# Two decay rows computed by GpSimd's power function instead of ScalarE's exponential

## The chip, the cores and the metric

The kernel runs on one core of one Trainium2 chip. The metric is the device time of one execution in microseconds (us), the lower the better. It is the median of several executions; for the kernel before these are 1487.79, 1488.18 and 1490.1 us.

## The reference

Two transformer layers run one after the other on x of 2048 tokens by 128 features, float32. Each layer is an attention with 16 heads of 8 features and then a mixture of experts; silu(c) times a matrix gives the shifts, scales and gates around both. What the change touches is the second layer's attention, in which every score is multiplied by a decay that falls with the distance of the two tokens:

```python
# layer 0
h = _layernorm(x) * (1 + ca) + sa
scores = einsum('bihd,bjhd->bhij', q, k) / sqrt(8) + bias[clip(i - j + 128, 0, 256)]
x = x + ga * (softmax(scores) @ v @ W_out + b_out)
x = x + gb * (mean of 2 shared experts + top 2 of 8 experts)(layernorm(x) * (1 + cb) + sb)
# layer 1
idx = jnp.arange(S, dtype=jnp.float32)
decay = jnp.exp(-LAMBDA_DECAY * TIME_STEP * jnp.abs(idx[:, None] - idx[None, :]))   # 0.01 * 0.01
scores = scores * decay[None, None, :, :]
attn = jax.nn.softmax(scores, axis=-1)
x = x + ga * (attn @ v @ Wo)
x = x + gb * layernorm(spiking mixture of experts(layernorm(x) * (1 + cb) + sb))
```

## The kernel before, in words

Each of the five engines has its own instruction stream, written out by hand; semaphores (`wait_ge`, `then_inc`) order them. The stages are: a prologue (loads, modulation, layer norm, projections; until about 60 us), the first attention, the first mixture of experts, the second attention, the second mixture of experts.

**Attention.** It is cut into 16 blocks (4 chunks of 512 queries by 4 groups of 4 heads). Each block has 16 tiles of 128 keys with 4 heads, so 64 items of 128 x 512 scores. Three items make a slot. For a slot TensorE forms the scores (line 1313) into one of two sets of PSUM banks, ScalarE exponentiates 1536 columns into the ring `pr` of 5 slots (line 1007), and three slots later TensorE multiplies with the values (line 1333). In the first attention the tiles near the diagonal need the relative bias, which VectorE multiplies into `pr` (line 1996, both inputs in SBUF) before the value product may run. ScalarE may fill a ring slot again only when the value product that read it is done (`av_done`).

Between the slots lie helper steps, whose slots a planner (`Plan`) fixed by a count of VectorE's work. For the first attention these are above all query and key units: TensorE makes a product (L1227 for queries, L1235 for keys), VectorE adds a bias from PSUM into `yb` (L1813, L1824), casts `yb` to `hib` (L1712, SBUF to SBUF), and forms the remainder from `hib` and `yb` (L1709, two SBUF inputs). At the end of each block VectorE copies the accumulators into `ot` (L2009). It waits there for `gates_ready`, since GpSimd uses `ot` as scratch in `gates()`.

**GpSimd** makes constants in the prologue (iota and masks, among them the two rows `dup[:, 0, :]` and `dup[:, 1, :]`, each 0, 1, ... 511 in all partitions, lines 773 and 774), then five casts `hib` (L795) and four products `vlo` (L800), then a few constants that end with `zrow` (L819), and then waits for the flag and for the end of the first block's biased tiles. After that come `gates()` (L826 to L836, with `gates_ready` at L834 and `xb_ready` at L836), `fold0()` and `weights1()`, each behind a further block.

**The decay** is factored: exp(-a|i-j|) is the product of a row for queries and one for keys. `dup[:, 0, :]` holds exp(-a i) and `dup[:, 1, :]` exp(a i) for i below 512, with a = 0.0001. ScalarE makes them in the prologue (L1034, L1035) and counts `decays` up. VectorE waits for both counts (L2167) before it prepares `dtri` (L2168), a correction for the diagonal tiles, which ScalarE exponentiates at L1037. The rows are read only in the second layer, by `weighted` (L1732), 64 times.

Of the kernel before, what the change touches and what calls it, by code (L numbers as in the profile page):

```python
# [7 lines left out]
P = 128  # L8
# [5 lines left out]
CW = 512  # L14
# [39 lines left out]
DECAY = 0.01 * 0.01  # L54
# [14 lines left out]
ALU = mybir.AluOpType  # L69
ACT = mybir.ActivationFunctionType  # L70
# [178 lines left out]
def adaln_two_layers(nc, t, out):  # L249

    with ExitStack() as ctx:
        names = set()

        def sb(name, shape, dt=F32, scope=ctx):
            return scope.enter_context(nc.sbuf_tensor("sb_" + name, shape, dt))

        def sem(name):
            assert name not in names
            names.add(name)
            return ctx.enter_context(nc.semaphore(name))  # L260
# [37 lines left out]
        iota_p = sb("iota_p", [PARTS * E1, 4])  # L298
        sel8 = sb("sel8", [PARTS * E1, E1])
        dup = sb("dup", [P, 2, CW])  # L300
        dtri = sb("dtri", [P, P])
        marks = sb("marks", [1, 16])

# [148 lines left out]
        decays = sem("decays")  # L452
# [292 lines left out]
        def _(pool):  # L745
            g = nc.gpsimd
            self_n = [0]

            def link(ins):
                self_n[0] += 1  # L750
                ins.then_inc(pool_self, 1)
                pool.wait_ge(pool_self, self_n[0])
# [65 lines left out]
            iota(iota_b[:], [[1, BLOCKS[0][1]]], 0, 0)  # L818
            g.memset(zrow[:], 0.0).then_inc(plan_consts, 1)  # L819

            def gates():

                pool.wait_ge(rows_ready, 1)
                rv = rows[:].rearrange("p a b d -> p (a b) d")
                rowsgn = ot[:].rearrange("p (a d) -> p a d", a=4)
                link(g.tensor_scalar(rowsgn, rv, 0.0, 2.0, ALU.is_ge, ALU.mult))  # L826
                link(g.tensor_scalar(rowsgn, rowsgn, -1.0, None, ALU.add))
                link(g.tensor_tensor(rv, rv, rowsgn, ALU.mult))
                link(g.tensor_scalar(rv, rv, 0.25, None, ALU.max))
                link(g.tensor_tensor(rv, rv, rowsgn, ALU.mult))  # L830
                pool.wait_ge(ld_out0, 16 * 2)
                link(g.tensor_tensor(wout0[:], wout0[:], rows[:, 0, 0, :], ALU.mult))
                link(g.tensor_tensor(borow[:], borow[:], rows[:, 0, 0, :], ALU.mult))
                g.memset(marks[0:1, 2:3], 0.0).then_inc(gates_ready, 1)  # L834
                pool.wait_ge(xn_ready, NC)
                g.tensor_tensor(x[:], x[:], borow[:].unsqueeze(1).to_broadcast([P, NT, D]), ALU.add).then_inc(xb_ready, 1)  # L836
# [21 lines left out]
            def fast0():  # L858
                pool.wait_ge(fixed[0], fixes_until(NT))
                gates()  # L860
                pool.wait_ge(fixed[0], fixes_until(2 * NT))
                fold0()
                pool.wait_ge(fixed[0], fixes_until(3 * NT))
                weights1()

            def general0():
                gates()
                fold0()
                weights1()
# [72 lines left out]
        def _(act):  # L942
            a_ = nc.scalar
# [87 lines left out]
            a_.activation(cexp[:], ccol[:], ACT.Exp, scale=-1.0).then_inc(silu_exp, 1)  # L1031

            act.wait_ge(consts, 1)
            a_.activation(dup[:, 0, :], dup[:, 0, :], ACT.Exp, scale=-DECAY).then_inc(decays, 1)  # L1034
            a_.activation(dup[:, 1, :], dup[:, 1, :], ACT.Exp, scale=DECAY).then_inc(decays, 1)  # L1035
            act.wait_ge(decays, 3)
            a_.activation(dtri[:], dtri[:], ACT.Exp, scale=2 * DECAY).then_inc(decays, 1)  # L1037
            act.wait_ge(mod_done, 1)
            ln_out(0, 0, 0, 5)
# [74 lines left out]
            for n in range(NC * E1):  # L1114
                if n + E1 < NC * E1:
                    relu1(n + E1)
                c, e = divmod(n, E1)
# [9 lines left out]
        def _(pe):  # L1127
# [102 lines left out]
            def key_unit(L, step, w):  # L1230
                _, g, c = step
                aux_free(L, step, w)
                cols = slice(CW * c, CW * (c + 1))
                if L == 0:
                    ins = mm(bank(w.bank[step]), wst[:, 1, P * g:P * (g + 1)], hT[:, cols], start=True, stop=True)  # L1235
                else:
                    ins = mm(bank(w.bank[step]), wupst[:, P * g:P * (g + 1)], lat[:, cols], start=True, stop=True)
                ins.then_inc(w.psum, 1)
# [414 lines left out]
        def _(dve):  # L1653
# [3 lines left out]
            def link(ins):  # L1657
                self_n[0] += 1
                ins.then_inc(dve_self, 1)
                dve.wait_ge(dve_self, self_n[0])  # L1660
# [67 lines left out]
            def weighted(L, u, v_, c, src):  # L1728

                sign = v_ ^ u  # L1730
                far = DECAY * (CW * c - S // 2)
                return v.scalar_tensor_tensor(yb[:], src, float(np.exp(far if sign else -far)), dup[:, sign, :],  # L1732
                                              ALU.mult, ALU.mult)

            def key_version1(g, c, src):

                cols = slice(CW * c, CW * (c + 1))
                link(weighted(1, 1, 0, c, src))
                split(keys(0, g)[:, cols], 1).then_inc(k_ready[1], 1)
                dve.wait_ge(k_ready[1], 2 * (NC * g + c) + 1)  # L1740

            def key_version2(g, c, src, read):
                cols = slice(CW * c, CW * (c + 1))
                weighted(1, 1, 1, c, src).then_inc(read[0], 1)
                dve.wait_ge(*read)
                split(keys(1, g)[:, cols], 1).then_inc(k_ready[1], 1)
                dve.wait_ge(k_ready[1], 2 * (NC * g + c) + 2)

            def query_version1(b, src):
                c = b // NG  # L1750
                link(weighted(1, 0, 0, c, src))
                split(qst[:, b % 2, 0, :], 0).then_inc(q_ready[1], 1)
                dve.wait_ge(q_ready[1], 2 * b + 1)
# [64 lines left out]
            def key_unit(L, step, w):  # L1818
                _, g, c = step
                wait_use(step, w)  # L1820
                if L == 1:
                    key_version1(g, c, bank(w.bank[step]))
                    return
                v.tensor_scalar(yb[:], bank(w.bank[step]), bst[:, 1, g:g + 1], None, ALU.add).then_inc(w.read, 1)  # L1824
                dve.wait_ge(w.read, w.use[step] + 1)
                split(kst[:, g, CW * c:CW * (c + 1)], 1).then_inc(k_ready[0], 1)
                dve.wait_ge(k_ready[0], NC * g + c + 1)
# [14 lines left out]
            def ln_step(L, step):  # L1842
                _, c, j = step
                lo, hi = TC * c, TC * (c + 1)
                if j == 0:
                    moments(lambda k: x[:, k, :], lo, hi)
                    rsqrt_guess(lo, hi)
                elif j == 1:
                    for _ in range(3):
                        rsqrt_newton(lo, hi)  # L1850
                else:
                    ln_rows(L, 1, c)
# [311 lines left out]
            link(v.tensor_tensor(silu[:], cexp[:], ccol[:], ALU.mult))  # L2164
            v.tensor_copy(silub[:], silu[:].unsqueeze(2).to_broadcast([P, 2, P])).then_inc(silu_done, 1)
            dve.wait_ge(consts, 1)
            dve.wait_ge(decays, 2)  # L2167
            v.tensor_scalar(dtri[:], dtri[:], 0.0, None, ALU.min).then_inc(decays, 1)  # L2168
            dve.wait_ge(ld_x[0], 16)
            ln(0, 0, 0)  # L2170
# [185 lines left out]
            for n in range(NC * E1):  # L2356
                weigh1(n)
                c, e = divmod(n + 1, E1)
# [23 lines left out]
```

## Time and profile before

| | |
|---|---|
| median of 3 | 1488.18 us |
| profiled execution, device time | 1486.01 us |
| its span, first to last instruction | 1484.3 us |
| busy: TensorE matmul / ScalarE / VectorE / GpSimd | 87% / 73% / 41% / 10% |
| mean granted clock of TensorE | 0.935 of full speed |

The span is shorter than the execution by 1.7 us, which lie around it. In the profile PE is TensorE (PEld its weight loads), ACT is ScalarE, DVE VectorE, POOL GpSimd and SP SyncE; SPq is the DMA queue of SP. L1007 is line 1007 of the kernel. Busy shares are averages over stages with different limits.

### The profile page before, as it was taken

Reading aid. Unit: us, or ns where it says so; the run is one execution under the profiler, and the core shown is the slowest. Engines: PE = TensorE matmul, PEld = TensorE weight load, DVE = VectorE, ACT = ScalarE, POOL = GpSimd, SP = SyncE. Lnnn points to the kernel's source line nnn. Section 1 sums busy time; section 2 is a strip of 40 time slices with the busy share of each in tenths; the row PEclk is TensorE's granted clock in tenths of the full one; section 3 lists DMA queues with packets and bytes.
Section 4 is the critical chain, followed back from the end, with each engine's and each line's share of the span. In section 5 each row is a group of like instructions: output and inputs, shape, how many; then the busy total and the mean of one; then the engine's idle time right before and its main releaser. Section 6 shows DMA issues by size and latency. Waiting matters only on the chain.

```text
span 1484.3 us, 21235 instructions
## 1 busy us (share of the span) xinstructions
PE 1293.2 (87%) x8454; PEld 471.9 (32%) x8459; DVE 615.0 (41%) x1533; ACT 1078.9 (73%) x1006; POOL 148.8 (10%) x163
## 2 busy tenths in 40 slices
PE   5799999999999978888876788999999999978996
PEld 4222222232222217775453222222222222223232
DVE  6545453444345334221634566243242243224236
ACT  2499989999999974443321678999989999963131
POOL 2241000000000702561400000000000000000000
PEclk9799999999999998999987799999999999988588
DMA  2123212112421326881101000000000000000000
GB/s 64 43 76 104 59 58 57 58 58 76 136 70 47 118 79 194 275 266 56 29 1 33 0 1 0 1 2 1 1 1 1 1 1 1 1 1 2 0 0 28
DMA packets 67316, 74.26 MB, mean 50 GB/s; under 512 B 12928, under 2 KB 58715, under 8 KB 67212
## 3 DMA queue, kind: packets, MB, share of 16 engines
q1 hardware_dynamic: 58540, 44.43, 9.9%
q0 software_dynamic: 8672, 28.41, 6.0%
q8 instruction: 69, 1.13, 0.3%
q14 instruction: 35, 0.29, 0.1%
HBM read 63.55 MB, written 13.48 MB: 52 GB/s over the span
## 4 chain that ended last, share of the span: by engine, by line
PE 58%; ACT 15%; issue 13%; DVE 13%; DMA 1%; SPq 0%; DVEq 0%; POOL 0%; ACTq 0%; POOLq 0%
PE ps L1333 19%; ACT sb_pr L1007 13%; PE ps L1313 11%; PE ps L1472 3%; PE ps L1480 3%; PE ps L1588 2%; PE ps L1504 2%; PE ps L1227 2%; PE ps L1490 2%; DVE sb_pr L1996 2%; DVE sb_yb L1732 2%; PE ps L1609 1%; DVE ps L2003 1%; PE ps L1235 1%; DVE sb_hib L1712 1%
## 5 line engine op out<-in xcount | busy, mean ns | idle before, releaser
L1007 ACT ACTIVATE sb_pr<-ps 128x1536 f32<-128x1536 f32 (+1 forms) x684 | 934.3, 1500 | 61.3 <-PE ps L1313 52.8
L1333 PE MATMUL ps<-sb_pr,sb_vh 128*9 128x512 f32 x3072 | 409.7, 606 | 1.5 <-DVE sb_pr L1996 1.3
L1313 PE MATMUL ps<-sb_qst,sb_kst 32*128 32x512 f32 (+3 forms) x1664 | 275.6, 480 | 37.3 <-ACT sb_pr L1007 27.5
L1313 PEld LDWEIGHTS ps<-sb_qst,sb_kst 32*128 32x128 f32 x1664 | 109.6, 185 | 390.8 <-ACT sb_pr L1007 348.2
L1996 DVE TENSOR_TENSOR sb_pr<-sb_pr,sb_tb 128x1024 f32<-128x1024 f32 (+7 forms) x108 | 111.1, 1063 | 78.9 <-ACT sb_pr L1007 77.6
L1333 PE MATMUL ps<-sb_pr,sb_vlo 128*9 128x512 f32 x1024 | 135.8, 603 | 2.6 <-DVE sb_pr L1996 2.4
L1313 PE MATMUL ps<-sb_qst,sb_kB 32*128 32x512 f32 (+3 forms) x576 | 103.9, 470 | 22.9 <-ACT sb_pr L1007 22.4
L2003 DVE TENSOR_TENSOR ps<-ps,sb_dtri 128x384 f32<-128x384 f32 (+2 forms) x128 | 52.1, 430 | 114.6 <-PE ps L1313 114.6
L1058 ACT ACTIVATE sb_hb<-ps,sb_wring 128x128 f32<-128x128 f32 x184 | 52.5, 369 | 59.7 <-PE ps L1472 59.7
L1313 PEld LDWEIGHTS ps<-sb_qst,sb_kB 32*128 32x128 f32 x576 | 41.2, 186 | 154.5 <-ACT sb_pr L1007 138.2
L2009 DVE COPY sb_ot<-ps 128x512 f32<-128x512 f32 x32 | 22.1, 690 | 157.1 <-PE ps L1333 157.1
L1333 PEld LDWEIGHTS ps<-sb_pr,sb_vh 128*9 128x9 f32 x3072 | 45.8, 89 | 98.2 <-issue 85.6
L1732 DVE SCALAR_TENSOR_TENSOR sb_yb<-ps,sb_dup 128x512 f32<-128x512 f32 x64 | 44.2, 691 | 61.7 <-PE ps L1227 53.3
L882 POOL DMA_INDIRECT hs<-sb_xall,sb_slots x32 | 34.3, 1071 | 344.0 <-DVE sb_slots L1982 334.6
L1472 PE MATMUL ps<-sb_hTb,sb_wring 128*128 128x128 f32 x368 | 51.5, 284 | 18.3 <-issue 15.5
L1110 ACT ACTIVATE sb_rbuf<-ps 128x512 f32<-128x512 f32 x32 | 19.1, 597 | 57.1 <-PE ps L1588 43.8
L888 POOL DMA_INDIRECT sb_wring<-wcat,sb_wix x46 | 45.0, 978 | 88.7 <-PE ps L1480 82.3
L1472 PEld LDWEIGHTS ps<-sb_hTb,sb_wring 128*128 128x128 f32 x368 | 46.0, 196 | 21.7 <-issue 19.0
L1480 PE MATMUL ps<-sb_wring,sb_hb 128*128 128x128 f32 x368 | 48.7, 275 | 0.5 <-ACT sb_hb L1058 0.5
L2252 DVE TENSOR_TENSOR sb_ysb<-ps,sb_rows 128x128 f32<-128x128 f32 x46 | 13.4, 291 | 79.7 <-PE ps L1480 77.0
L1588 PE MATMUL ps<-sb_contT,sb_w 65*128 65x512 f32 x64 | 45.8, 824 | 0.0
L2331 DVE TENSOR_TENSOR sb_hbuf<-sb_rbuf,ps 128x512 f32<-128x512 f32 x32 | 21.8, 686 | 57.6 <-PE ps L1596 46.1
(308 smaller groups left out, 1119.9 us busy)
## 6 DMA issues: line engine op xcount, KB each, us to landing
sb_tb<-relrows SPq DMA_DIRECT2D x32, 768.0 KB
wcat<-in_L_ffn_W_dram SPq DMA_DIRECT2D x16, 256.0 KB, 7.1
hs<-sb_zrow SPq DMA_DIRECT2D x1, 2944.0 KB, 16.0
ys<-sb_ysb SPq DMA_DIRECT2D x46, 64.0 KB
sb_hsb<-hs SPq DMA_DIRECT2D x10, 256.0 KB, 5.7
sb_x<-in_L_attn_x_dram SPq DMA_DIRECT2D x4, 256.0 KB, 5.3
sb_w<-in_L_ffn_sW_dram SPq DMA_DIRECT2D x4, 256.0 KB
out_dram<-sb_fo SPq DMA_DIRECT2D x4, 256.0 KB, 2.3
```

Source lines behind the costliest of these rows:

```text
L882: g.indirect_dma_start(hs, bass.IndirectOffsetOnAxis(ap=slots[:, a, k:k + 1], axis=0), xall[:, k, :], None)\
L888: g.indirect_dma_start(wring[:, b % RW, :], None, wcat, bass.IndirectOffsetOnAxis(ap=wix[:, b:b + 1], axis=0))\
L1007: a_.activation(probs(L, lo, hi), ps[:, b:b + hi - lo, :], ACT.Exp).then_inc(exp_done[L], 1)
L1058: a_.activation(hb[:, b % HB, P * k:P * (k + 1)], ps[:, b % 3, P * k:P * (k + 1)], ACT.Gelu, bias=wring[:, b % RW, 2 * HID0 + k:2 * HID0 + ...
L1313: last = mm(ps[:, n % (SL * SLOTS), lo:hi], keys(v, g)[part, P * kb:P * (kb + 1)], qst[part, b % 2, v, lo:hi], start=True, stop=True)
L1333: last = mm(ps[32 * h:32 * h + VM, 6 + b % 2, :], v_[:, kb, GH * g + h, 0:VM], probs(L, GH * t + h, GH * t + h + 1)[:, 0, :], start=(kb == ...
L1472: mm(ps[:, b % 3, P * k:P * (k + 1)], wring[:, b % RW, P * k:P * (k + 1)], hTb[:, q % 2, P * i:P * (i + 1)], start=True, stop=True).then_i ...
L1480: last = mm(ps[:, 3 + b % 2, 0:P], hb[:, b % HB, P * k:P * (k + 1)], wring[:, b % RW, HID0 + D * k:HID0 + D * (k + 1)], start=(k == 0), st ...
L1588: mm(bank(n % 2), w11[:, HID1 * e:HID1 * (e + 1)], contT[:, CW * c:CW * (c + 1)], start=True, stop=True).then_inc(hh_psum, 1)
L1732: return v.scalar_tensor_tensor(yb[:], src, float(np.exp(far if sign else -far)), dup[:, sign, :], ALU.mult, ALU.mult)
L1996: v.tensor_tensor(p_, p_, e_[:, :, P * a:P * (a + n)], ALU.mult).then_inc(fixed[0], 1)
L2003: v.tensor_tensor(s_, s_, dtri[:].unsqueeze(1).to_broadcast([P, hi - lo, P]), ALU.mult)\
```

## The change

ScalarE's two activations on `dup` are gone, and with them VectorE's wait for them. GpSimd, behind `zrow` and ahead of its wait for the first attention's flag, writes e into a new column `euler`, multiplies each `dup` row in place by -a or +a, and replaces it by e to that power, with `euler` broadcast over the 512 columns as the base. ScalarE's wait ahead of `dtri` counts to 1 instead of 3, and VectorE waits for all four counts where it first uses a row of chunk 0 (`c == 0`).

```diff
@@ -298,6 +298,7 @@
         dup = sb("dup", [P, 2, CW])
+        euler = sb("euler", [P, 1])
         dtri = sb("dtri", [P, P])
@@ -818,6 +819,12 @@
             iota(iota_b[:], [[1, BLOCKS[0][1]]], 0, 0)
             g.memset(zrow[:], 0.0).then_inc(plan_consts, 1)
 
+            link(g.memset(euler[:], float(np.e)))
+            for sign in range(2):
+                link(g.tensor_scalar(dup[:, sign, :], dup[:, sign, :], (-DECAY, DECAY)[sign], None, ALU.mult))
+                g.tensor_tensor(dup[:, sign, :], euler[:, 0:1].to_broadcast([P, CW]), dup[:, sign, :], ALU.pow)\
+                 .then_inc(decays, 1)
+
             def gates():
@@ -1031,9 +1038,7 @@
             act.wait_ge(consts, 1)
-            a_.activation(dup[:, 0, :], dup[:, 0, :], ACT.Exp, scale=-DECAY).then_inc(decays, 1)
-            a_.activation(dup[:, 1, :], dup[:, 1, :], ACT.Exp, scale=DECAY).then_inc(decays, 1)
-            act.wait_ge(decays, 3)
+            act.wait_ge(decays, 1)
             a_.activation(dtri[:], dtri[:], ACT.Exp, scale=2 * DECAY).then_inc(decays, 1)
@@ -1729,6 +1734,8 @@
                 far = DECAY * (CW * c - S // 2)
+                if c == 0:
+                    dve.wait_ge(decays, 4)
                 return v.scalar_tensor_tensor(yb[:], src, float(np.exp(far if sign else -far)), dup[:, sign, :],
                                               ALU.mult, ALU.mult)
@@ -2164,7 +2171,6 @@
             dve.wait_ge(consts, 1)
-            dve.wait_ge(decays, 2)
             v.tensor_scalar(dtri[:], dtri[:], 0.0, None, ALU.min).then_inc(decays, 1)
```

## Rows read from the trace of the kernel before

**Rows 1.** The page: the span, busy time by engine, the costliest group.
```profile
span 1484.3 us, 21235 instructions
PE 1293.2 (87%) x8454; PEld 471.9 (32%) x8459; DVE 615.0 (41%) x1533; ACT 1078.9 (73%) x1006; POOL 148.8 (10%) x163
...
L1007 ACT ACTIVATE sb_pr<-ps 128x1536 f32<-128x1536 f32 (+1 forms) x684 | 934.3, 1500 | 61.3 <-PE ps L1313 52.8
```
**Rows 2.** Timeline, prologue: start, us, engine, line, operation [idle before, releaser].
```profile
4.30 0.63 ACT L1034 ACTIVATE sb_dup<-sb_dup 128x512 f32<-128x512 f32 x1 [0.37 <-POOL sb_dtri L755]
...
4.83 0.61 ACT L1035 ACTIVATE sb_dup<-sb_dup 128x512 f32<-128x512 f32 x1
...
5.55 0.23 DVE L2168 TENSOR_SCALAR sb_dtri<-sb_dtri 128x128 f32<-128x128 f32 x1 [0.54 <-ACT sb_dup L1035]
...
7.57 5.25 PE L1420 MATMUL ps<-sb_silu,sb_wmod 128*128 128x1 f32 x24 [7.57 <-DMA sb_wmod<-in_L_wmod_dram]
...
16.16 0.78 ACT L952 ACTIVATE sb_hT<-ps,sb_mod 128x512 f32<-128x512 f32 x1 [10.04 <-DVE sb_bqs L2182]
```
**Rows 3.** Chain that ended last, in order of time: start, us, what; its first transfer.
```profile
2.74 4.69 DMA sb_wmod<-in_L_wmod_dram
```
**Rows 4.** Timeline of GpSimd, from its last constant to the end of gates().
```profile
57.91 0.21 POOL L819 MEMSET sb_zrow<- 128x128 f32 x1
78.03 1.94 POOL L826 TENSOR_SCALAR sb_ot<-sb_rows 128x512 f32<-128x512 f32 x1 [19.92 <-DVE sb_pr L1996]
80.06 1.51 POOL L827 TENSOR_SCALAR sb_ot<-sb_ot 128x512 f32<-128x512 f32 x1
81.65 1.29 POOL L828 TENSOR_TENSOR sb_rows<-sb_rows,sb_ot 128x512 f32<-128x512 f32 x1
...
87.42 0.09 POOL L834 MEMSET sb_marks<- 1x1 f32 x1
87.48 4.57 POOL L836 TENSOR_TENSOR sb_x<-sb_x,sb_borow 128x2048 f32<-128x2048 f32 x1
```
**Rows 5.** Timeline of VectorE, start of the first attention until 114 us.
```profile
64.16 0.75 DVE L1813 TENSOR_SCALAR sb_yb<-ps,sb_bst 128x512 f32<-128x512 f32 x1 [2.89 <-PE ps L1227]
64.95 0.43 DVE L1712 CAST sb_hib<-sb_yb 128x512 fp32r<-128x512 f32 x1
...
69.19 4.56 DVE L1996 TENSOR_TENSOR sb_pr<-sb_pr,sb_tb 128x1024 f32<-128x1024 f32 x3
...
90.73 1.60 DVE L1712 CAST sb_hib<-sb_yb 128x512 fp32r<-128x512 f32 x1
...
103.50 0.68 DVE L2009 COPY sb_ot<-ps 128x512 f32<-128x512 f32 x1
...
111.71 1.65 DVE L1712 CAST sb_hib<-sb_yb 128x512 fp32r<-128x512 f32 x1
113.39 0.75 DVE L1709 SCALAR_TENSOR_TENSOR sb_qst<-sb_hib,sb_sgn,sb_yb 128x512 fp32r<-128x512 f32 x1
```
**Rows 6.** Every cast of L1712: count, duration in ns min/median/max.
```profile
L1712 DVE CAST sb_hib<-sb_yb x91: 426/427/1645, 64.9 to 1279.3; 128x512 fp32r<-128x512 f32 x91
```
**Rows 7.** Timelines of GpSimd and VectorE where both run at once.
```profile
33.49 1.19 POOL L800 TENSOR_TENSOR sb_vlo<-sb_vh,sb_wlo 128x576 f32<-128x576 f32 x1
33.56 1.66 DVE L1709 SCALAR_TENSOR_TENSOR sb_qst<-sb_hib,sb_sgn,sb_yb 128x512 fp32r<-128x512 f32 x1 [1.65 <-POOL sb_hib L795]
...
112.04 2.76 POOL L846 TENSOR_SCALAR sb_w<-sb_w 128x1024 f32<-128x1024 f32 x1
```
**Rows 8.** Chain that ended last, 60 to 80 us: start, us, what.
```profile
70.47 1.90 PE ps L1333 x8
```
**Rows 9.** Timeline of ScalarE from 78 us.
```profile
78.25 22.06 ACT L1007 ACTIVATE sb_pr<-ps 128x1536 f32<-128x1536 f32 x16 [1.10 <-PE ps L1313]
```
**Rows 10.** First and last use of the decay rows, L1732: duration, first to last start.
```profile
L1732 DVE SCALAR_TENSOR_TENSOR sb_yb<-ps,sb_dup x64: 680/691/693, 730.6 to 1278.5; 128x512 f32<-128x512 f32 x64
```

**Rows 11.** Busy time by stretch (stretch: length, PE, PEld, DVE, ACT, POOL busy, granted clock, DMA).
```profile
58.00:78.00 20.00, 15.45 (x56) 3.91 (x56) 12.05 (x17) 9.94 (x7) 0.11 (x1) 0.51 0.00 0
```

## The prediction

> **What bounds the kernel now.** I read the page first: busy time by engine and the costliest groups. TensorE is busy for 87% of the span, ScalarE for 73%, GpSimd for 10% [rows 1]. The reader is to see there that GpSimd has room on average, and that the exponentials of L1007, 684 of 1.50 us, are most of ScalarE's work. But the change lies in two short stretches, and what it is worth is read from these: the prologue until 8 us, where two activations leave, and 58 to 103 us, where GpSimd gets the new work. So I went on to the timeline of the prologue, then to that of GpSimd and of VectorE at the start of the first attention, then to the chain of work that ended last in the same stretches, and last to places where GpSimd and VectorE run at once.
>
> In the prologue the chain runs through the load of `wmod`, which lands at 7.43 us [rows 3]; TensorE begins the modulation at 7.57 us, released by it [rows 2]. At the start of the first attention the chain runs through VectorE and TensorE in turn: query unit at 64.16, key unit, first biased tile at 69.19, value products at 70.47 [rows 5, 8]. From 78.25 us on ScalarE sets the pace: 16 exponentials take 22.06 us without a gap [rows 9]. What is lost before that is not made up behind it.
>
> **What leaves.** ScalarE's activations at 4.30 and 4.83, 0.63 and 0.61 us long, and VectorE's wait of 0.54 us ahead of `dtri` [rows 2]. ScalarE then has nothing that its next consumer lacks: its first real work (L952) starts at 16.16 after 10.04 us idle, released by VectorE's work on the modulation, which itself hangs on the `wmod` load. VectorE's layer norm may start 0.54 us sooner, but TensorE transposes its rows only behind the modulation. I take the gain as 0. Bounds: below, 0, for nothing is added here; above, 1.24 us, if all of both activations were on the path.
>
> **The waits.** `weighted` gets a wait in 16 of its 64 calls: keys of chunk 0 (4 groups by 2 versions) and queries of chunk 0 (the same). The first call is at 730.6 us [rows 10], long after GpSimd is done unless one power takes some 330 us. Such a wait that is already met costs at most the gap that one takes between linked instructions: L1813 ends at 64.91 and the cast starts at 64.95, so 0.04 us [rows 5], and 16 of them 0.6 us. Most lie where VectorE has slack, so I take 0.
>
> **What GpSimd gets.** It finishes `zrow` at 58.12 and waits until 78.03, 19.92 us [rows 4]. The new work goes in there: a memset (0.1, as L834), two multiplications of 128x512 by a constant (1.51 each, as L827, with some 0.08 us between linked instructions), and two powers, each P long. The trace has no power. From below, it can't be faster than one product of the same shape by the same engine: 1.29 us (L828) [rows 4]. From above I have no row. A power is a logarithm, a product and an exponential. If each of the two functions takes six or seven multiply-adds and each of these is a pass like L828, that is about 15 passes, 15 x 1.29 = 19.4 us; with range reduction and full precision some 30 to 45 passes, 39 to 58 us. These are estimates from one row. I take P = 19.4 and keep 1.3 to 58 for the range.
>
> If GpSimd's work bothered no one, there is room: 0.2 + 2 x 1.6 + 2P has to fit into 19.9 us for gates() to start on time, so P up to 8. Beyond it gates() gets late, but `gates_ready` comes at 87.5 and VectorE asks for it only at 103.50, the first L2009 [rows 4, 5]: 16 us more. `xb_ready` is asked for only after four blocks. So on this count P up to 16 is free, and then each us costs two: 3.4 + 2P - 35.9.
>
> **The cost that I expect: VectorE is shut out.** The normal cast of L1712 takes 0.427 us, 91 of them, yet the longest takes 1.645 [rows 6]. Both long ones shown stand beside GpSimd: the cast of 90.73 ends at 92.33, just behind the end of L836, a GpSimd product that ran since 87.48 and ended at 92.05 [rows 4, 5]. The two-input L1709 of 33.56, normally 0.75 us, takes 1.66 and gets on only when GpSimd's product L800, 33.49 to 34.68, is about over [rows 5, 7]. So a VectorE instruction of these two kinds waits for the end of a GpSimd product already running. A power in the form of a two-input instruction should hold it for its whole P.
>
> With P = 19.4: the first power starts at 58.12 + 0.2 + 1.6 = 59.9 and ends at 79.3. The cast of 64.95 is held until then: P - 5.0 = 14.4 us, and behind it on VectorE stand the key unit and the biased tiles, whose end releases the value products of 70.47 [rows 5, 8]. VectorE then gets its cast and L1709 (1.2 us) while GpSimd does its second multiplication, which costs about 1 us more between them; then the second power starts and holds the next cast, L1709 or biased tile for another P. All of L1996 (4.56 us for the first three) has two SBUF inputs [rows 5]. So the delay is (P - 5) + P + 1 = 2P - 4 = 34.8 us. TensorE is held with it, since the ring has 5 slots and ScalarE can't exceed it. gates() follows the same delayed tiles and stays hidden. Nothing behind absorbs it.
>
> The Trainium skill states this as a lock (SBUF — State Buffer, section Who interferes with whom): the port pair shared by the two engines goes to whoever issues first for the whole instruction, and the other fully blocks. The two rows above agree. One place speaks against it: the cast of 111.71 ends at 113.36 and the next L1709 takes its plain 0.75 us, though GpSimd's L846 runs from 112.04 to 114.80 [rows 5, 7]. By the rule the sum is 2P - 4; by this row a hold can end early, and the sum would fall towards 0.
>
> **Sum.** 1486.0 (own time of the profiled execution) + 34.8 + 0 = 1520.8. The median of the runs shown is 2.2 us above that execution, so 1523 us in the terms of the median.
>
> **Rivals.**
> 1. *Nothing to see.* Either P is under 3.5 or so (2P - 4 within 3 us), or it is up to 16 and VectorE isn't held, as the row at 111.71 has it. For it: 20 us idle on GpSimd and 16 more until `gates_ready` is asked for. Against it: with the hold a power would have to be less than three passes like L828, without it no more than twelve; and the two rows of held instructions. Time: 1488. This is the case of the other side; its point of decision is P = 3.5 with the hold and P = 16 without it.
> 2. *No hold, but gates() late.* P over 17; VectorE's L2009 at 103.50 waits for `gates_ready`, and the blocks behind it with it. At P = 30: 3.4 + 60 - 35.9 = 27.5 us, 1516. In the trace after, VectorE's casts keep 0.43 us and one long wait stands ahead of L2009.
> 3. *A very slow power*, 100 passes or more (a routine that handles values one by one). 100 passes are P = 129 us, and with the hold 2P - 4 = 254 us: 1742. Nothing in the trace excludes it.
> 4. *Faster.* The 1.24 us of ScalarE come through in full and VectorE's order happens to fall better at the start of the attention. 1485 by the first alone, still within 0.2%; to be seen it would need 3 us.
>
> **Chances.** Hold with P of 3.5 to 58: 0.45. Nothing to see: 0.27. gates() late: 0.10. Very slow: 0.14. Faster: 0.04. About 0.2%, 3 us, is what a measurement of this kernel can tell from no change. So faster 0.04, same 0.27, slower 0.69. The predicted time is that of the first case. Its own range is 1491 (P = 3.5, 2P - 4 = 3, with the 2.2) to 1600 (P = 58, 2P - 4 = 112). The range given, 1486 to 1600, takes in the hidden case and the late gates; left out are the very slow power and the faster case, nearly 2 in 10. If both engines stop in a stretch where TensorE's clock has already risen, the restart costs more: eight value products take 1.90 us at 70.47, in a stretch whose granted clock is 0.51, the 1.2 GHz level [rows 8, 11]; that is inside the range.
>
> **What would show it.** The two powers stand in GpSimd's timeline with their P. Right: a cast L1712 near 65 us with a duration of P - 4.6 instead of 0.43, a second VectorE instruction just as long some 4 us behind it, and the start of ScalarE's gapless stretch moved from 78.25 by 2P - 4. Wrong in the size alone: the same picture with another P. Wrong in the mechanism: casts of 0.43 us inside a running power. L952 should start at 16.16 as before; if it starts 0.5 us or more sooner, the early activations did lie on the path.

## The result, and the profile after

The kernel after takes 1626.57 us (median of 4, 1623.29 to 1632.76), that of before 1489.14 us in the same set. The ratio is 1.0914, with a 95% interval of 1.0861 to 1.0968. The prediction was 1523 us with a range of 1486 to 1600, so the direction was right, the time lies above the range, and the mechanism on which the sum rested was not what happened. A power takes 81.95 us instead of 19.4, and what costs the time is a wait for `gates_ready` instead of a VectorE that is shut out.

The page of after: the span and the busy times, the costliest groups with the idle time ahead of them. The profiled execution is the slowest of the four, 1632.76 us.

```profile
span 1630.8 us, 21256 instructions
...
PE 1309.5 (80%) x8459; PEld 477.7 (29%) x8459; DVE 613.1 (38%) x1533; ACT 1077.7 (66%) x1004; POOL 315.3 (19%) x168
...
L1014 ACT ACTIVATE sb_pr<-ps 128x1536 f32<-128x1536 f32 (+1 forms) x684 | 934.4, 1501 | 194.7 <-PE ps L1318 189.0
...
L825 POOL TENSOR_TENSOR sb_dup<-sb_euler,sb_dup 128x512 f32<-128x512 f32 x2 | 163.9, 81955 | 0.2
...
L2016 DVE COPY sb_ot<-ps 128x512 f32<-128x512 f32 x32 | 22.1, 691 | 288.0 <-PE ps L1338 157.1 <-POOL sb_marks L841 130.9
```

ScalarE's exponentials are as busy as before (934.4 us against 934.3), but the idle time ahead of them is 194.7 us instead of 61.3 [rows 1]. GpSimd has 166.5 us more work, of which L825, the two powers, is 163.9. The last line names the whole cost: the 32 copies into `ot` (L2009 before, L2016 now) waited 157.1 us for TensorE, as before, and 130.9 us more for a GpSimd memset of L841, which is where `gates_ready` is counted.

The timeline of GpSimd in the kernel after, the stretch that answers to [rows 4]:

```profile
58.34 0.21 POOL L820 MEMSET sb_zrow<- 128x128 f32 x1
58.49 0.10 POOL L822 MEMSET sb_euler<- 128x1 f32 x1
58.68 1.49 POOL L824 TENSOR_SCALAR sb_dup<-sb_dup 128x512 f32<-128x512 f32 x1
60.25 81.96 POOL L825 TENSOR_TENSOR sb_dup<-sb_euler,sb_dup 128x512 f32<-128x512 f32 x1
142.30 1.50 POOL L824 TENSOR_SCALAR sb_dup<-sb_dup 128x512 f32<-128x512 f32 x1
143.88 81.95 POOL L825 TENSOR_TENSOR sb_dup<-sb_euler,sb_dup 128x512 f32<-128x512 f32 x1
225.81 1.94 POOL L833 TENSOR_SCALAR sb_ot<-sb_rows 128x512 f32<-128x512 f32 x1
...
234.73 0.09 POOL L841 MEMSET sb_marks<- 1x1 f32 x1
234.79 4.53 POOL L843 TENSOR_TENSOR sb_x<-sb_x,sb_borow 128x2048 f32<-128x2048 f32 x1
```

And that of VectorE beside it, which answers to [rows 5]:

```profile
65.39 0.43 DVE L1717 CAST sb_hib<-sb_yb 128x512 fp32r<-128x512 f32 x1
65.85 0.75 DVE L1714 SCALAR_TENSOR_TENSOR sb_qst<-sb_hib,sb_sgn,sb_yb 128x512 fp32r<-128x512 f32 x1
...
69.63 4.56 DVE L2003 TENSOR_TENSOR sb_pr<-sb_pr,sb_tb 128x1024 f32<-128x1024 f32 x3
...
91.18 0.43 DVE L1717 CAST sb_hib<-sb_yb 128x512 fp32r<-128x512 f32 x1
...
234.92 0.69 DVE L2016 COPY sb_ot<-ps 128x512 f32<-128x512 f32 x1 [130.90 <-POOL sb_marks L841]
```

The reader is to see two things. First, inside the first power, which runs from 60.25 to 142.21, every cast takes its 0.43 us and L1714 its 0.75: nobody is shut out. The cast at 91.18 is even shorter than in before, where it took 1.60 beside L836, a GpSimd sum. Second, gates() begins when the second power ends, and the first copy into `ot` starts at 234.92 instead of 103.50, 131.42 us late. From about 105 us on VectorE, TensorE and ScalarE stand still: no matmul runs, and TensorE's granted clock in that stretch is 0.51, the 1.2 GHz level.

```profile
78.00:103.00 25.00, 24.86 (x171) 6.09 (x175) 8.13 (x12) 24.27 (x18) 25.00 (x1) 0.97 0.35 107
104.00:234.00 130.00, 0.00 (x0) 0.00 (x0) 0.02 (x1) 0.84 (x1) 129.42 (x9) 0.51 0.00 0
236.00:261.00 25.00, 24.23 (x152) 6.29 (x155) 14.71 (x18) 21.43 (x16) 8.96 (x5) 0.92 0.24 76
```

These are three stretches of the kernel after, with the columns of [rows 11]. The prediction's count for an undisturbed VectorE was 3.4 + 2P - 35.9. With P = 81.95 it gives 131.4 us. The wait is 130.90 us; of the shift of 131.42 us some 0.44 were there before, as the whole first attention starts that much later (VectorE's first unit at 64.61 instead of 64.16). So the count is right to about half a us.

The medians differ by 137.4 us, 6.0 more than the count. The trace places 2.2 of them right behind the wait. TensorE starts again at the lower clock (0.50 from 236 to 238 us, 0.54 until 240, 1.00 behind that; in before 1.00 in the same place), so its four transposes of L1226 take 1.09 us instead of 0.63 and VectorE gets on 0.46 us later. The four tiles of L2003 take 5.35 us instead of 3.60, beside L843. By then the shift is 133.7 us (ScalarE's 34th exponential stands at 249.35 instead of 115.67), and it stays 133.7 until the end of the first attention. The rest, about 4 us, arises in the stages behind, where the change leaves only its 16 waits in VectorE's stream, and its cause stays open; in this slowest execution the shift grows to 146.5 us there, of which 6.0 lie in the 64 matmuls of L1593 (926 ns each, in before 824). Executions of one and the same kernel differ by more than that: those of before in these studies lie between 1479.96 and 1500.01 us.

### The profile page after: what moved, and what is told of

Read it like the earlier page. It is cut to its first block, busy times and chain, and to the rows that moved or that the text cites. A ratio compares the mean times of both kernels' runs of the same rounds, so it can differ in the third digit from the quotient of the medians.

```text
span 1630.8 us, 21256 instructions
## 1 busy us (share of the span) xinstructions
PE 1309.5 (80%) x8459; PEld 477.7 (29%) x8459; DVE 613.1 (38%) x1533; ACT 1077.7 (66%) x1004; POOL 315.3 (19%) x168
## 4 chain that ended last, share of the span: by engine, by line
PE 52%; issue 17%; ACT 13%; DVE 11%; POOL 6%; DMA 1%; SPq 0%; DVEq 0%; POOLq 0%; ACTq 0%
PE ps L1338 16%; ACT sb_pr L1014 12%; PE ps L1318 10%; POOL sb_dup L825 5%; PE ps L1593 3%; PE ps L1477 3%; PE ps L1485 2%; PE ps L1509 2%; PE ps L1232 2%; PE ps L1495 2%; DVE sb_pr L2003 2%; DVE sb_yb L1739 1%; PE ps L1614 1%; DVE ps L2010 1%; DVE sb_hib L1717 1%
## 5 line engine op out<-in xcount | busy, mean ns | idle before, releaser
L1014 ACT ACTIVATE sb_pr<-ps 128x1536 f32<-128x1536 f32 (+1 forms) x684 | 934.4, 1501 | 194.7 <-PE ps L1318 189.0
L825 POOL TENSOR_TENSOR sb_dup<-sb_euler,sb_dup 128x512 f32<-128x512 f32 x2 | 163.9, 81955 | 0.2
L2003 DVE TENSOR_TENSOR sb_pr<-sb_pr,sb_tb 128x1024 f32<-128x1024 f32 (+7 forms) x108 | 112.9, 1080 | 78.9 <-ACT sb_pr L1014 77.5
L1226 PE MATMUL ps<-sb_ident,sb_ot 128*128 128x128 f32 x128 | 21.1, 289 | 137.8 <-DVE sb_ot L2016 137.8
L2016 DVE COPY sb_ot<-ps 128x512 f32<-128x512 f32 x32 | 22.1, 691 | 288.0 <-PE ps L1338 157.1
L1318 PE MATMUL ps<-sb_qst,sb_kB 32*128 32x512 f32 (+3 forms) x576 | 103.4, 472 | 22.8 <-ACT sb_pr L1014 22.3
L1226 PEld LDWEIGHTS ps<-sb_ident,sb_ot 128*128 128x128 f32 x128 | 13.7, 143 | 152.7 <-issue 152.7
L1593 PE MATMUL ps<-sb_contT,sb_w 65*128 65x512 f32 x64 | 51.8, 926 | 0.0
```

Source lines behind the costliest of these rows:

```text
L825: g.tensor_tensor(dup[:, sign, :], euler[:, 0:1].to_broadcast([P, CW]), dup[:, sign, :], ALU.pow)\
L1014: a_.activation(probs(L, lo, hi), ps[:, b:b + hi - lo, :], ACT.Exp).then_inc(exp_done[L], 1)
L1226: last = tr(ps[:, w.bank[step], P * k:P * (k + 1)], ot[:, P * k:P * (k + 1)], ident[:])
L1318: last = mm(ps[:, n % (SL * SLOTS), lo:hi], keys(v, g)[part, P * kb:P * (kb + 1)], qst[part, b % 2, v, lo:hi], start=True, stop=True)
L1593: mm(bank(n % 2), w11[:, HID1 * e:HID1 * (e + 1)], contT[:, CW * c:CW * (c + 1)], start=True, stop=True).then_inc(hh_psum, 1)
L2003: v.tensor_tensor(p_, p_, e_[:, :, P * a:P * (a + n)], ALU.mult).then_inc(fixed[0], 1)
```

## The experiments

The cuts of code are against the kernel after; that of `columns_96_add_late` is against `columns_96`, those of `products_early`, `small_powers` and `power_prices` are against the kernel before; `...` stands for lines left out.

**The powers at another place.** `late_powers` moves all five new instructions to the end of weights1().

```diff
-            link(g.memset(euler[:], float(np.e)))
-            for sign in range(2):
...
                 spread(wupst[:], wup1[:, 0, :], 32).then_inc(stacked[1], 1)
+                link(g.memset(euler[:], float(np.e)))
+                for sign in range(2):
...
```

> The memset, the two multiplications and the two powers stand at the end of weights1() instead of ahead of gates(): GpSimd idles there from 144 us to the first scatter at 478.6 us in the trace of before, 334 us, and two powers of 82 us take 167. Theory (the 137 us are VectorE's wait for gates_ready and little else): 1488 to 1490, within 0.2% of before, and VectorE's casts keep 0.43 us beside the powers. Rival A (a running power takes something from the other engines wherever it stands, a share of the 6 to 15 us that the wait of 131 us leaves unexplained): 1494 or more. Rival B (the two early activations did lie on a path): 1485 to 1487.

Measured: 1489.95 us against 1488.79, ratio 1.0006 (0.9981 to 1.0031). The powers stand at 145.75 and 229.43 with 82.01 and 81.95 us, and nobody waits for them. VectorE's casts inside them keep 0.43 us; one two-input instruction at the start of the first is held (see *Where a power starts* below). So two powers of 82 us are free where GpSimd idles: rival A asked for 1494 us or more, and the upper end of the interval is 1493.4. Rival B, 1485 to 1487, isn't excluded by this time.

**One power.** Row 1 goes back to ScalarE.

```diff
-            for sign in range(2):
+            for sign in range(1):
...
-            act.wait_ge(decays, 1)
+            a_.activation(dup[:, 1, :], dup[:, 1, :], ACT.Exp, scale=DECAY).then_inc(decays, 1)
+            act.wait_ge(decays, 2)
```

> Row 0 by the power, row 1 by ScalarE's early activation as before. Theory: the wait ahead of the first L2016 is 0.2 + 1.6 + 82 - 35.9 = 48 us in place of 131, the time 1489 + 48 + 3 = 1540. Rival (a power is slow because it is the first call of its kind, or the second runs only because of the first): another length than 82 us for the one power, and a time off this line.

Measured: 1540.1 us against 1488.79, ratio 1.0348 (1.0299 to 1.0397). The one power takes 81.96 us. The waits of VectorE, 58 to 160 us (waiter, releaser, total us, times, longest):

```profile
DVE sb_ot L2017 <- POOL sb_marks L841: 48.6, 1, 48.6
```

Expected were 48. One power and one multiplication less, 83.5 us, shorten the wait by 82.3 us: beyond the free room each us in front of gates() costs about one us.

**A part of the columns.** `columns_96` raises columns 0 to 95 only and leaves the others to ScalarE.

```diff
-                link(g.tensor_scalar(dup[:, sign, :], dup[:, sign, :], (-DECAY, DECAY)[sign], None, ALU.mult))
-                g.tensor_tensor(dup[:, sign, :], euler[:, 0:1].to_broadcast([P, CW]), dup[:, sign, :], ALU.pow)\
+                part = dup[:, sign, 0:96]
+                link(g.tensor_scalar(part, part, (-DECAY, DECAY)[sign], None, ALU.mult))
+                g.tensor_tensor(part, euler[:, 0:1].to_broadcast([P, 96]), part, ALU.pow)\
...
+            a_.activation(dup[:, 0, 96:], dup[:, 0, 96:], ACT.Exp, scale=-DECAY).then_inc(decays, 1)
+            a_.activation(dup[:, 1, 96:], dup[:, 1, 96:], ACT.Exp, scale=DECAY).then_inc(decays, 1)
...
```

> The powers make only columns 0 to 95 of each row, ScalarE's two early activations the other 416. Theory (time per column, 82 / 512 = 0.160 us, no fixed part): each power 15.4 us, with the multiplications 32.5 in all, under the 35.9 us that are free; no wait ahead of the first L2016, 1488 to 1490. Rival (a large fixed part in a power): each power well above 15.4 us and a wait of twice the excess.

Measured: 1493.81 us against 1488.79, ratio 1.0048 (1.0025 to 1.0071). The powers take 15.66 and 16.22 us, `gates_ready` comes at 101.0, and no VectorE instruction waits for it. Yet it is 5 us slower, so the expectation missed. The timelines of the two engines in this kernel show why:

```profile
100.98 5.34 POOL L844 TENSOR_TENSOR sb_x<-sb_x,sb_borow 128x2048 f32<-128x2048 f32 x1
...
100.50 7.44 DVE L2006 TENSOR_TENSOR sb_pr<-sb_pr,sb_tb 128x1024 f32<-128x1024 f32 x2 [2.41 <-ACT sb_pr L1015]
107.87 0.68 DVE L2019 COPY sb_ot<-ps 128x512 f32<-128x512 f32 x1
```

The two biased tiles took 1.23 and 1.76 us in before. Here the second one begins while GpSimd adds `borow` to `x` and isn't through before that sum ends at 106.32. This is the kind of hold that I had forecast, by a sum and not by a power: the late gates() puts its last instruction on top of the tiles.

**The sum elsewhere.** `columns_96_add_late` is `columns_96` with this sum moved to the end of fold0().

```diff
-                pool.wait_ge(xn_ready, NC)
-                g.tensor_tensor(x[:], x[:], borow[:].unsqueeze(1).to_broadcast([P, NT, D]), ALU.add).then_inc(xb_ready, 1)
...
                 g.memset(marks[0:1, 3:4], 0.0).then_inc(gb_folded, 1)
+                pool.wait_ge(xn_ready, NC)
+                g.tensor_tensor(x[:], x[:], borow[:].unsqueeze(1).to_broadcast([P, NT, D]), ALU.add).then_inc(xb_ready, 1)
```

> As columns_96, but the sum of x and borow (L844 there, 5.34 us, 100.98 to 106.32) moves from the end of gates() to the end of fold0(), so that it runs about 121 us instead. In columns_96 VectorE's two biased tiles of 100.5, 2.99 us together in before, took 7.44 and L2019 came at 107.9 instead of 103.5. Theory (a running GpSimd sum or product with two SBUF inputs holds VectorE's two-input instructions to its end): the two tiles take 3.0 us again, L2019 comes at 103.5, 1488 to 1490. Rival (the powers of 96 columns cost the 4.7 us in another way): the time stays at 1493 or 1494.

Measured: 1488.86 us against 1488.26, ratio 1.0 (0.9973 to 1.0026). From its timelines, GpSimd first:

```profile
113.80 4.55 POOL L855 TENSOR_TENSOR sb_x<-sb_x,sb_borow 128x2048 f32<-128x2048 f32 x1
...
99.31 3.14 DVE L2006 TENSOR_TENSOR sb_pr<-sb_pr,sb_tb 128x1024 f32<-128x1024 f32 x2 [2.42 <-ACT sb_pr L1015]
102.37 0.68 DVE L2019 COPY sb_ot<-ps 128x512 f32<-128x512 f32 x1
...
113.84 4.80 DVE L1720 CAST sb_hib<-sb_yb 128x512 fp32r<-128x512 f32 x1
```

The tiles are back at 3.14 us and the 5 us are gone. The sum now holds a cast for 4.4 us of its 4.80, but that cast belongs to a key unit which is needed only a block later, so the hold costs nothing there. The same hold is dear ahead of a biased tile and free ahead of a key unit.

**Scratch of its own.** `own_scratch` keeps the early powers and takes away what makes VectorE wait.

```diff
-                rowsgn = ot[:].rearrange("p (a d) -> p a d", a=4)
+                rowsgn = wring[:, 4, 0:CW].rearrange("p (a d) -> p a d", a=4)
...
-                    dve.wait_ge(gates_ready, 1)
                     v.tensor_copy(ot[:], bank(6 + b % 2)).then_inc(acc_copied[L], 1)
```

> gates() takes its scratch from a weight buffer that nobody uses yet (wring slot 4) in place of ot, so VectorE's copy into ot has no wait for gates_ready any more; the powers stay early. Theory: the wait of 131 us goes, and the next wait in the order takes its place: TensorE's output projection asks for gates_ready (L1251 at 201.9 us in before, against 234.7 in after) and VectorE's addition for xb_ready (203.1 against 239.3), 36 us: 1488 + 36 = 1524. Rival (the power's length costs by itself, not through ot): near 1626.

Measured: 1529.91 us against 1488.79, ratio 1.0283 (1.0243 to 1.0322). With the same two powers of 82 us 97 of the 137 us are gone. What took the place of the wait, from the waits between 58 and 260 us:

```profile
DVE sb_x L1846 <- POOL sb_x L843: 37.2, 1, 37.2
...
PE ps L1256 <- POOL sb_marks L841: 32.6, 1, 32.6
```

Expected were 36 us for VectorE; L1846 starts at 239.46 instead of 203.10, 36.4 us later, of which 0.5 were there before. The two waits overlap, so they count once. The time is 5.9 us above the 1524 expected. Of these some 4 arise right behind the wait: the four biased tiles there take 7.25 us instead of 4.63, beside GpSimd's late work, and ScalarE's exponentials, 0.5 us late ahead of the wait, are 40.6 us late behind it. The rest stays open.

**Products in place of powers.** `products_early` has ScalarE's rows as before, and 32 products on a scratch buffer where the powers stood.

```diff
...
+            link(g.memset(euler[:], 1.0))
+            link(g.memset(wring[:, 4, 0:CW], 1.0))
+            for n in range(32):
+                base = euler[:, 0:1].to_broadcast([P, CW]) if n < 12 else wring[:, 4, 0:CW]
+                link(g.tensor_tensor(wring[:, 4, 0:CW], base, wring[:, 4, 0:CW], ALU.mult))
```

> The rows come from ScalarE as before. GpSimd, where the powers stood, runs 32 products of 128 x 512 on a scratch buffer of its own: the first 12 with a broadcast column as the first input, the form of the power, then 20 with two full inputs. Theory (products hold VectorE, powers don't, whatever the form of the inputs): 32 x 1.37 = 44 us, so gates_ready comes near 112 and VectorE waits some 8 us for it, and beside the products casts and two-input instructions take up to 1.3 us more each, in both forms: 1500 to 1506 in all. Rival A (it is the broadcast input that frees the port): casts at 65 and 68 us keep 0.43 us, those at 85 to 97 don't. Rival B (products don't hold either): all casts 0.43 us, 1497.

Measured: 1498.26 us against 1488.26, ratio 1.0069 (1.0041 to 1.0097), 2 us under the expectation; `gates_ready` came at 110.5 and the wait was 6.95 us. Lines of its timeline, GpSimd and VectorE:

```profile
57.66 16.43 POOL L826 TENSOR_TENSOR sb_wring<-sb_euler,sb_wring 128x512 f32<-128x512 f32 x12
74.17 25.82 POOL L826 TENSOR_TENSOR sb_wring<-sb_wring 128x512 f32<-128x512 f32 x20
...
63.78 0.79 DVE L1719 CAST sb_hib<-sb_yb 128x512 fp32r<-128x512 f32 x1
64.60 1.41 DVE L1716 SCALAR_TENSOR_TENSOR sb_qst<-sb_hib,sb_sgn,sb_yb 128x512 fp32r<-128x512 f32 x1
...
68.74 11.31 DVE L2003 TENSOR_TENSOR sb_pr<-sb_pr,sb_tb 128x1024 f32<-128x1024 f32 x6
...
96.38 1.27 DVE L1719 CAST sb_hib<-sb_yb 128x512 fp32r<-128x512 f32 x1
97.69 1.41 DVE L1716 SCALAR_TENSOR_TENSOR sb_kst<-sb_hib,sb_sgn,sb_yb 128x512 fp32r<-128x512 f32 x1
```

Casts of 0.79 and 1.27 us instead of 0.43, every L1716 at 1.41 instead of 0.75, and six biased tiles in 11.31 us instead of 6.54, with a broadcast as with a full first input. One of the five casts, at 66.83, keeps its 0.43. So products hold VectorE in both forms and rivals A and B fall: it is the power that is different. The hold goes both ways: a product takes 1.04 us where VectorE idles and up to 2.43 us beside the biased tiles.

**Short powers.** `small_powers` asks whether a power holds VectorE if it is short or has a full tile as base.

```diff
...
+            for n in range(13):
+                w = wring[:, 4, 0:8] if n < 9 else wring[:, 4, 0:64]
+                base = wring[:, 4, 64:128] if n >= 11 else euler[:, 0:1].to_broadcast([P, 8 if n < 9 else 64])
+                link(g.tensor_tensor(w, base, w, ALU.pow))
```

> The rows come from ScalarE as before. Where the powers stood, GpSimd runs 9 powers of 128 x 8 (1.71 us each in power_prices), 2 of 128 x 64 with the broadcast column as base and 2 of 128 x 64 with a full tile as base (0.44 + 64 x 0.158 = 10.6 us each), about 60 us in all, so VectorE waits for gates_ready some 24 us: 9 x 1.79 + 4 x 10.7 = 58.9, + 0.7 for two memsets, - 35.9 = 23.7 us: about 1514. Theory (it is the power's slow pace through its columns that leaves VectorE its port, whatever the inputs): casts and two-input instructions keep 0.43 and 0.75 us, or lose a few tenths where a short power starts or ends. Rival A (an instruction is held to the end of a power too, if the power is short enough to have read all at once): beside the nine short ones casts and L1709 take up to 1.7 us more. Rival B (the broadcast base frees the port in a power): VectorE is held up to 10 us beside the last two.

Measured: 1514.68 us against 1487.37, ratio 1.0173 (1.0111 to 1.0234), as expected; the copy into `ot` comes at 128.16, 24.7 us later than in before. The timeline of VectorE beside the short powers (until 75 us) and beside the last two (96.71 to 117.9):

```profile
64.95 0.43 DVE L1720 CAST sb_hib<-sb_yb 128x512 fp32r<-128x512 f32 x1
65.41 0.75 DVE L1717 SCALAR_TENSOR_TENSOR sb_qst<-sb_hib,sb_sgn,sb_yb 128x512 fp32r<-128x512 f32 x1
...
100.09 1.76 DVE L2004 TENSOR_TENSOR sb_pr<-sb_pr,sb_tb 128x1536 f32<-128x1536 f32 x1 [0.15 <-ACT sb_pr L1015]
128.16 0.69 DVE L2017 COPY sb_ot<-ps 128x512 f32<-128x512 f32 x1 [26.31 <-POOL sb_marks L842]
```

Beside powers of both lengths every cast keeps 0.43 us and every L1717 0.75; of the biased tiles one of 128x256 loses 0.10 us, the others at most 0.04. Beside the last two powers, with the full tile as base, only biased tiles ran, and they lost nothing; `power_prices` has a cast of 0.43 and a two-input instruction of 0.75 us inside a power with a full tile as base (308.22 and 308.68 us). Rivals A and B fall. That it is the slow pace that leaves the port free fits, but nothing here shows it: there was no other operation as slow as a power to set beside it.

**Where a power starts.** Two VectorE instructions that came right behind the start of a power of 512 columns were held after all, a cast in `own_scratch` and a two-input instruction in `late_powers`:

```profile
143.92 81.95 POOL L825 TENSOR_TENSOR sb_dup<-sb_euler,sb_dup 128x512 f32<-128x512 f32 x1
144.21 1.03 DVE L1717 CAST sb_hib<-sb_yb 128x512 fp32r<-128x512 f32 x1
...
145.75 82.01 POOL L860 TENSOR_TENSOR sb_dup<-sb_euler,sb_dup 128x512 f32<-128x512 f32 x1
145.98 1.40 DVE L1713 SCALAR_TENSOR_TENSOR sb_kst<-sb_hib,sb_sgn,sb_yb 128x512 fp32r<-128x512 f32 x1
```

If each then took its plain time, the cast was released at 145.24 - 0.43 = 144.81 and the other at 147.38 - 0.75 = 146.63, that is 0.89 and 0.88 us behind the start of the power. So a power doesn't leave VectorE alone altogether; it holds it in its first 0.9 us and no longer. The row that spoke against the prediction gives the same figure: the cast of 111.71 in before was released at 113.36 - 0.43 = 112.93, 0.89 us behind the start of L846 [rows 5, 7]. The sums let go only near their end: by the same working 0.14 us ahead of it for the tile in `columns_96` and for the cast in `columns_96_add_late`. These are estimates from single rows. What GpSimd does in those 0.9 us no run tests.

**What a power costs.** `power_prices` sets powers of other sizes and values at the end of weights1(), 145 to 319 us, where GpSimd idles; the rows come from ScalarE. The helper `try_` is one linked `g.tensor_tensor(k, base, k, op)` on a part `k` of the scratch.

```diff
...
+                try_(P, 256, ALU.pow)
+                try_(P, 128, ALU.pow)
+                try_(P, 8, ALU.pow)
+                try_(16, 128, ALU.pow)
+                try_(1, 128, ALU.pow)
+                link(g.memset(wring[:, 4, 0:CW], 5.0))
+                try_(P, 128, ALU.pow)
+                link(g.memset(wring[:, 4, 0:CW], 0.0))
+                try_(P, 128, ALU.pow)
+                link(g.memset(wring[:, 4, 0:CW], 0.5))
+                try_(P, 128, ALU.pow, wring[:, 4, 128:256])
+                try_(P, 512, ALU.mult)
+                try_(P, 512, ALU.mult, wring[:, 4, 0:CW])
```

> The rows come from ScalarE as before. At the end of weights1(), where GpSimd idles, stand powers of other sizes and values on a scratch buffer: 128 x 256, 128 x 128, 128 x 8, 16 x 128, 1 x 128 (e to values at or near 0.05 and 1.05), 128 x 128 with exponents of 5 and of 0, 128 x 128 with a full tile as base, and two products of 128 x 512, with a broadcast and a full first input. Theory (a vector routine that steps through columns, all partitions at once): 41, 20.5, 1.3 us, and 20.5 for 16 and for 1 partition too, whatever the values; products 1.3 us. Rival (one value after another, or a branch on the value): 16 x 128 and 1 x 128 far under 20.5, or exponents of 0 far off 20.5. The time stays 1488 in both.

Measured, in groups by shape (count, busy us, mean ns):

```profile
L864 POOL TENSOR_TENSOR sb_wring<-sb_euler,sb_wring 128x128 f32<-128x128 f32 x3 | 62.2, 20721 | 0.2
L864 POOL TENSOR_TENSOR sb_wring<-sb_euler,sb_wring 128x256 f32<-128x256 f32 x1 | 41.2, 41161 | 0.1
L864 POOL TENSOR_TENSOR sb_wring<-sb_wring 128x128 f32<-128x128 f32 x1 | 22.3, 22338 | 0.1
L864 POOL TENSOR_TENSOR sb_wring<-sb_euler,sb_wring 16x128 f32<-16x128 f32 x1 | 20.7, 20717 | 0.1
L864 POOL TENSOR_TENSOR sb_wring<-sb_euler,sb_wring 1x128 f32<-1x128 f32 x1 | 20.7, 20705 | 0.1
L864 POOL TENSOR_TENSOR sb_wring<-sb_euler,sb_wring 128x8 f32<-128x8 f32 x1 | 1.7, 1710 | 0.1
L864 POOL TENSOR_TENSOR sb_wring<-sb_euler,sb_wring 128x512 f32<-128x512 f32 x1 | 1.0, 1041 | 0.1
```

From 128x8 to 128x128 are 120 columns and 19.01 us, so 0.158 us a column and 0.44 us ahead of them; for 512 columns that is 81.5, measured 81.95. One, 16 and 128 partitions cost the same, and so do exponents of 1.05, 5 and 0 (the three 128x128, of which two stand alone in the timeline with 20.73 and 20.71 us). It steps through columns, all partitions at once. The powers work in place, so the exponents of the later small ones are larger than the expectation says; as the value doesn't matter, nor does that. The rival falls. The one execution took 1496.72 us, within the spread of before (1479.96 to 1500.01), so nothing follows from that time.

**What leaves, by itself.** `rows_of_ones` has no early activations, no wait of VectorE for them, and no powers. Both rows are 1.0, so the decay along the rows is left out of the second layer.

```diff
-            iota(dup[:, 0, :], [[1, CW]], 0, 0)
-            iota(dup[:, 1, :], [[1, CW]], 0, 0)
+            g.memset(dup[:, 0, :], 1.0)
+            g.memset(dup[:, 1, :], 1.0)
...
```

> The two early activations and VectorE's wait are gone and nothing comes in their place: both rows are filled with 1.0, so the decay is left out of the second layer apart from its constant factors. It prices what the change removes. Theory (the chain of the prologue runs through the load of wmod): 1488 to 1490. Rival (the activations or the wait of 0.54 us lie on a path): 1487 or less, by up to 1.2 us.

Measured: 1486.83 us against 1488.26, ratio 0.9997 (0.9969 to 1.0026). Three lines of this kernel, from the timelines of VectorE and ScalarE and from the chain:

```profile
4.84 0.22 DVE L2166 TENSOR_SCALAR sb_dtri<-sb_dtri 128x128 f32<-128x128 f32 x1
...
16.41 0.78 ACT L953 ACTIVATE sb_hT<-ps,sb_mod 128x512 f32<-128x512 f32 x1 [10.94 <-DVE sb_bqs L2180]
...
2.74 4.94 DMA sb_wmod<-in_L_wmod_dram
```

VectorE starts on `dtri` 0.71 us sooner (4.84 against 5.55), ScalarE's idle time ahead of its first real work grows from 10.04 to 10.94 us, and that work starts at 16.41, no sooner than the 16.16 of before [rows 2], since `wmod` landed at 7.68 instead of 7.43. The delay is the same 0.25 us in both. The median alone would sit with the rival (1487 or less), and a gain of up to 4.6 us can't be excluded by the time alone; the trace shows none.

## Why the prediction was wrong, by its own steps

**"What leaves" at 0: right as far as can be told.** In `rows_of_ones` the first real work of ScalarE is as late as the landing of `wmod`, 0.25 us, and gains nothing; the time alone doesn't decide. In the kernel after that work (L959) starts at 16.48 instead of 16.16, so the sign that the prediction named for activations on the path, a start 0.5 us sooner, is absent.

**The waits at 0: right within what can be told.** `late_powers` has all 16 and stands at 1.0006.

**P = 19.4 us: the size that failed first.** The estimate was 15 passes of a GpSimd product of 1.29 us; a power is 81.95 / 1.29 = 63 and a half such passes. Even its upper end, 45 passes and 58 us, was short, and the case of a very slow power was set at 100 passes and more with a chance of 0.14. The lower end came from a row; the upper end was an argument about how many multiply-adds a power has, with no row behind it. The range should have left it far more open.

**VectorE shut out, 2P - 4: the mechanism that failed.** With the true P it would give 160 us and 1648. ScalarE's gapless stretch starts at 78.69 instead of 78.25, and not 2P - 4 later. The rows behind the forecast, a cast of 1.60 and L1709 of 1.66 us, were read rightly for what they were, except that L836 is a sum and not a product: `products_early`, `columns_96` and the cast of 4.80 in `columns_96_add_late` show that sums and products do hold VectorE's casts and two-input instructions, the sums to within 0.14 us of their end. What failed is "A power in the form of a two-input instruction should hold it for its whole P". It has the same form, and of its 82 us it holds the first 0.9. The row at 111.71, a hold that ends early, was the one that pointed there. The Trainium skill's rule (SBUF — State Buffer, section Who interferes with whom: a VectorE instruction in a 2-port mode and a GpSimd instruction exclude each other for the whole instruction) fits the casts beside the sum and the products here, up to 4.80 us. The casts of 0.43 us inside a power of 82 us contradict it, and there the measurement decides.

**Rival 2, gates() late: this is what happened.** Its condition (P over 17), its place (the first copy into `ot`), its formula (3.4 + 2P - 35.9) and its mark (casts at 0.43, one long wait ahead of that copy) all hold: 131.4 by the formula and a wait of 130.9 measured, 48 and 48.6 in `one_power`. It got a chance of 0.10 and only the price of P = 30; a power as slow as the third rival's was priced with the hold alone, at 1742. With P = 81.95 it gives 1488 + 131 = 1619, against 1626.57. What kept it small was that I gave the hold more weight than the row that spoke against it.

**"gates() ... stays hidden": failed.** It was put at nothing, and it is nearly the whole cost, 130.9 of 137.4 us.

**"P up to 16 is free": nearly.** With 96 columns P is 15.7 to 16.2 and no one waits for `gates_ready`. But the sum ended on the two biased tiles and cost 5 us (1.0048). The free room of 35.9 us counted only who waits for the semaphore and not what the shifted instructions run beside.

**"The restart costs more": right, and small.** The eight value products behind the wait take 1.90 us at the lower clock instead of 1.04, yet what reached VectorE is the 0.46 us of the transposes.

## What to carry to other kernels

Price an operation that the trace doesn't have by a short run of its own before it goes in front of other work; a power on GpSimd is 0.44 + 0.158 us a column whatever the partitions, at 512 columns some 63 times a product of 1.29 us. Before work is put into an idle gap of an engine, list what stands behind it on that engine and who needs that first: here the idle 20 us ended at a reuse of a scratch buffer 16 us later, and beyond these each us cost a full one. The same work at the end of the same engine's list was free.

## What the runs showed of the hardware that was not expected

- A GpSimd power doesn't hold VectorE behind its first 0.9 us (two records, with powers of 512 columns): casts of 0.43 us and two-input instructions of 0.75 us beside powers of 1.7, 10.6, 15.7 and 82 us. GpSimd products and sums do hold it: 0.79 to 1.27 us for four of five casts, 1.41 for the two-input instruction, up to 4.80 us beside a sum of 4.55. Why the power is different stays open.
- A GpSimd power costs the same for 1, 16 and 128 partitions (20.7 us for 128 columns), and for exponents of 1.05, 5 and 0. With a full tile of 0.5 as base it took 8% more (22.3 us); with bases of 1.0 both forms took 10.5 to 10.6 us at 64 columns, so it isn't the form alone.
- A product of 128x512 on GpSimd took 1.04 us at 317 us in `power_prices` and in `products_early` where VectorE idled, up to 2.43 us beside VectorE's biased tiles, and 1.29 us at 81.65 us in before, where VectorE idled too; why that one is longer stays open.
